# Four attention blocks on eight cores: first loads spread over two queues, context ahead of x, one filler product at the keys

## The edit

ScalarE's queue now carries x of slot 0, the small columns, and context and x of slot 1. SyncE's queue keeps slot 0's context and all weights, and the keys' weights are a transfer of their own (256 KB), apart from the queries'. In slot 0 the context is scaled ahead of the squares of x, and ScalarE empties the transposed context ahead of scaling its half of x. Ahead of slot 0's keys there is one unread product, not four.

```diff
-WEIGHTS_OF = {"k": "kq0", "q": "kq0", "v": "v0", ...
+WEIGHTS_OF = {"k": "k0", "q": "q0", "v": "v0", ...
 ORDER = [
-    "cnorm.0.0 xnorm.0.0 cscale.0.0 xscale.0.0 cT.0.0@0 xT.0.0@2 k.0.0@1 masks.0.0 km.0.0 marksT.0.0@4 q.0.0@6 "
+    "cnorm.0.0 cscale.0.0 xnorm.0.0 cT.0.0@0 xscale.0.0 xT.0.0@2 k.0.0@1 masks.0.0 km.0.0 marksT.0.0@4 q.0.0@6 "
...
         @block.sync
-            def load_slot(s):
-
-                sp.dma_start(CX[s][:, :], ctx[s]).then_inc(ctx_loaded[s], 16)
-                sp.dma_start(X[s][:, :, :], x[s].rearrange("(t p) c -> p t c", p=P)).then_inc(x_loaded[s], 16)
-
-            load_slot(0)
-            at = offsets["k0"][0]
-            sp.dma_start(W[:, at:at + 6 * D].rearrange("p (j n) -> p j n", j=3)[:, 0:3:2, :],
-                         wall[:, at:at + 6 * D].rearrange("p (j n) -> p j n", j=3)[:, 0:3:2, :]).then_inc(weights_in["kq0"], 16)
+            sp.dma_start(CX[0][:, :], ctx[0]).then_inc(ctx_loaded[0], 16)
+            load("k0", "k0")
+            load("q0", "q0")
             sp.wait_ge(marks_cleared, 1)
             sp.dma_start(MROW[0:P:32, :], mask...).then_inc(marks_loaded, 16)
             sp.dma_start(IDX[:, :], idx...).then_inc(idx_loaded, 16)
-            load_slot(1)
             load("v0", "v0")
...
         @block.scalar
+            act.dma_start(X[0][:, :, :], X_OF[0]).then_inc(x_loaded[0], 16)
+            act.dma_start(COLS[:, :], cols).then_inc(cols_in, 16)
             act.wait_ge(ones_ready, 1)
             act.activation(WARM[:, :], ONEF[:, :], ACT.Exp)
-            act.dma_start(COLS[:, :], cols).then_inc(cols_in, 16)
+            act.dma_start(CX[1][:, :], ctx[1]).then_inc(ctx_loaded[1], 16)
+            act.dma_start(X[1][:, :, :], X_OF[1]).then_inc(x_loaded[1], 16)
...
         @block.tensor
                 if st.name == "k" and s == 0:
-                    unread(bank(st)[:, 0:P], 4)
+                    unread(bank(st)[:, 0:P], 1)
```

More of the change, by code:

```diff
@@ L58 @@
 READERS = {"0": [("OUT", "0", 0)], "1": [("OUT", "1", 0)], "S": [("OUT", "S", 0)], "V3": [("v3", "3", 0), ("v3", "3", 1)]}
-WEIGHTS_OF = {"k": "kq0", "q": "kq0", "v": "v0", "v3": "V3", "k3": "K3", "q3": "Q3", "OUT3": "O3", "f1": "F1", "f2": "F2"}
+WEIGHTS_OF = {"k": "k0", "q": "q0", "v": "v0", "v3": "V3", "k3": "K3", "q3": "Q3", "OUT3": "O3", "f1": "F1", "f2": "F2"}
 ROWS = ["g_out", "g1", "b1", "g2", "b2", "b_ff2", "g3", "b3"]
@@ L335, in build @@
         PS = stack.enter_context(nc.psum_tensor("PS", [P, BANKS, 512], F32))
-        weights_in = {n: sem(f"weights_in_{n}") for n in [blk for blk, _ in BLOCK_WIDTHS] + ["kq0", "v0", *FOLLOWS]}
+        weights_in = {n: sem(f"weights_in_{n}") for n in [blk for blk, _ in BLOCK_WIDTHS] + ["k0", "q0", "v0", *FOLLOWS]}
         cols_in, rows_in, rows8_in = sem("cols_in"), sem("rows_in"), sem("rows8_in")
@@ L416, in build @@
         TABLE = [ROWS_OF_BOTH[r * 6 * D:(r + NROWS) * 6 * D] for r in FIRST_ROW]
+        X_OF = [x[s].rearrange("(t p) c -> p t c", p=P) for s in range(B)]
         block = stack.enter_context(nc.Block())
```

## The computation

```python
# x (16,256,256), ctx (16,120,256), idx (16,256) ints in 0..63, mask (16,120); H = 16 heads, D = 256
def L0(query, context, mask, Wq, Wk, Wv, Wo, g_q, g_c, g_out):
    q, c = rmsnorm(query, g_q), rmsnorm(context, g_c)         # x * rsqrt(mean(x*x) + eps) * g
    scores = heads(q @ Wq) @ heads(c @ Wk).T * 16 ** -0.5     # masked by mask
    return rmsnorm(query + merge(softmax(scores) @ heads(c @ Wv)) @ Wo, g_out)
# L1: relu(scores)^2 attention of each token over the 3 context rows around its idx; residual
# L2: causal self attention, attention over the context, feed-forward of 1024; three layernorms
# L3: 16 heads of 64 over the context (keys and values), then layernorm of out + input
x = L0(x, ctx, mask, ...); x = L1(x, ctx, idx, ...); x = L2(ctx, x, ...); x = L3(x, ctx, ctx, ...)
```

## Baseline

| | before |
|---|---|
| median of 3 runs | 226.8 us (226.26 to 227.04) |
| profiled execution, its own time | 227.71 us |
| span of its slowest core, which the profile shows | 225.7 us |
| granted clock of the eight cores | 0.989 to 1.000 |
| PE, DVE, ACT, POOL busy | 93%, 62%, 50%, 26% |
| chain that ended last, by engine | PE 60%, DVE 22%, DMA 7%, issue 4%, ACT 3% |

### Its profile

One profiled execution on the slowest core, in us unless ns is written; L12 is line 12 of the kernel. 1 busy time (PEld: TensorE's weight loads), 2 busy tenths in 40 slices (PEclk: granted clock), 3 DMA queues, 4 the chain that ended last, 5 costly groups with the idle time before them and its releaser, 6 DMA issues.

```text
span 225.7 us, 5002 instructions; the slowest of 8 cores (221.7 to 225.7 us)
## 1 busy us (share of the span) xinstructions
PE 209.4 (93%) x1983; PEld 161.7 (72%) x1983; DVE 140.4 (62%) x287; ACT 113.1 (50%) x323; POOL 58.2 (26%) x128
## 2 busy tenths in 40 slices
PE   5899999999998898979889999999999999999991
PEld 5788557687745467757665778867888888788780
DVE  5328464979999898485887873147247533567133
ACT  3756556663331114638327033432459578998700
POOL 3122730642000113536721113623500050000020
PEclk9999999999999999999999999999999999999999
DMA  5999926674308724757005000000000000000002
GB/s 99 286 282 336 349 109 201 206 277 142 87 0 213 131 99 75 106 55 210 3 1 189 0 3 0 3 0 0 4 0 0 0 3 0 0 4 0 3 2 91
DMA packets 26176, 20.13 MB, mean 89 GB/s; under 512 B 20718, under 2 KB 23130, under 8 KB 24874
## 3 DMA queue, kind: packets, MB, share of 16 engines
q1 hardware_dynamic: 25434, 16.67, 27.3%
q0 software_dynamic: 576, 3.15, 4.2%
q10 hardware_dynamic: 144, 0.01, 0.0%
HBM read 16.73 MB, written 3.09 MB: 88 GB/s over the span
## 4 chain that ended last, share of the span: by engine, by line
PE 60%; DVE 22%; DMA 7%; issue 4%; ACT 3%; POOL 2%; SPq 1%; POOLq 0%; DVEq 0%
PE PS L1061 17%; PE PS L1376 11%; DVE MX L910 5%; PE PS L1286 4%; DMA US<-scratch,ROW 4%; PE PS L1041 4%; PE PS L1257 4%; PE PS L1310 3%; PE PS L1301 3%; DVE US L886 3%; PE PS L1356 2%; PE PS L1119 2%; DMA X<-x 2%; DVE W1S L925 2%; DVE PT L923 2%
## 5 line engine op out<-in xcount | busy, mean ns | idle before, releaser
L910 DVE TENSOR_REDUCE MX<-PS 128x8 f32<-128x960 f32 (+2 forms) x32 | 32.1, 1047 | 12.8 <-PE PS L1200 6.6
L1061 PE MATMUL PS<-XT,W 128*128 128x256 f32 x144 | 33.3, 383 | 0.0
L1061 PEld LDWEIGHTS PS<-XT,W 128*128 128x128 f32 x144 | 26.6, 190 | 4.4 <-issue 0.6
L1376 PE MATMUL PS<-W,WIDE 128*128 128x256 f32 x128 | 28.7, 381 | 0.0
L1376 PEld LDWEIGHTS PS<-W,WIDE 128*128 128x128 f32 x128 | 24.0, 190 | 3.6 <-ACT WIDE L752 0.4
L596 POOL TENSOR_TENSOR RSTD<-VAR,NHALF 128x2 f32<-128x2 f32 (+1 forms) x10 | 6.5, 657 | 73.3 <-DVE VAR L1018 73.3
L785 ACT ACTIVATE US<-PS,NM 128x120 f32<-128x120 f32 x64 | 22.5, 425 | 3.6 <-DVE NM L917 3.6
L1061 PE MATMUL PS<-W,XT 128*128 128x256 f32 (+1 forms) x64 | 19.4, 441 | 0.5 <-ACT XT L696 0.5
L917 DVE TENSOR_REDUCE NM<-PS 128x4 f32<-128x480 f32 x16 | 9.6, 650 | 14.5 <-PE PS L1257 14.5
L1286 PE MATMUL PS<-US 32*120 32x256 f32 (+2 forms) x256 | 16.3, 368 | 1.5 <-ACT MXT L756 0.6
L1041 PE MATMUL PS<-W,CTS 128*120 128x256 f32 (+1 forms) x48 | 17.3, 489 | 0.0
(11 more groups left out here) (165 smaller groups left out, 382.2 us busy)
## 6 DMA issues: line engine op xcount, KB each, us to landing
W<-wall SPq DMA_DIRECT2D x9, 1024.0 KB, 10.0
scratch<-WIDE SPq DMA_DIRECT2D x6, 240.0 KB, 3.4
ROW<-rows SPq DMA_DIRECT2D x1, 1024.0 KB, 13.4
X<-x SPq DMA_DIRECT2D x2, 256.0 KB, 6.1
W<-wall SPq DMA_DIRECT2D x1, 512.0 KB, 7.2
W<-wall SPq DMA_DIRECT2D x2, 256.0 KB, 8.8
scratch<-WIDE SPq DMA_DIRECT2D x2, 256.0 KB, 2.7
VS<-scratch SPq DMA_DIRECT2D x4, 128.0 KB, 4.8
```

What stands on the lines that cost most here:

```text
L910: dve.tensor_reduce(dst, src, AX.X, ALU.max, negate=True).then_inc(d_empty[s], 1)
L1061: ins = pe.matmul(out, lhs[k], rhs[k], start=(k == 0), stop=(k == 1))
L1376: ins = pe.matmul(b[:, 0:D], WIDE[s][:, k * T + i * P:k * T + (i + 1) * P], w[:, k, :], start=(k == 0), stop=(k == 7))
```

## Expected

Slot 0's x was taken to set the early pace, then TensorE's chain of products; 1.28 us saved less 0.2 us lost gave about 1.1 us gained, so 225.7 us, range 224.7 to 227.3 us.

## Measured

Run time stayed within half a per cent, up by 0.44%.

| | before | after |
|---|---|---|
| median | 226.82 us (21 runs) | 227.80 us (21 runs, 226.80 to 228.66) |
| ratio to before | | 1.0044, 95% interval 1.0031 to 1.0057 |
| profiled execution, its own time | 227.71 us | 227.16 us |
| span of its slowest core | 225.7 us | 225.5 us |
| mean span of its eight cores | 223.5 us | 224.1 us |

The change made the kernel 0.44% slower, about 1.0 us. The two profiled executions hide this if only their slowest cores are read: that of before was a long one for its kernel (227.71 against a median of 226.82) and that of after a short one (227.16 against 227.80). The means of the eight cores differ the right way. Ratios here, and mean spans over timed executions, are taken over fast executions alone, and a ratio is not the quotient of the two medians beside it, from which it differs by up to 0.2%.

A forecast was written before the change was run, and what follows sets the result against it.

The forecast's parts named there:

- A sooner first product reaches the end nearly whole: TensorE goes from product to product until the gathered table's store at 34.78 us, so an earlier start is kept nearly whole.
- Three unread products less give 1.28 us: On TensorE ahead of slot 0's keys: removing three of four unread products saves three quarters of 1.71 us, 1.28 us.
- x gains nothing from its own queue: Slot 0's x transfer is issued some 0.5 us sooner but shares engines, and ScalarE scales context first: no gain for its norm.
- The keys find their operand and weights ready: At slot 0's keys: context's factor ready at 5.55 us, 256 KB of weights right behind the context, so no new wait.
- The new order costs 0.2 us: ScalarE empties the turned context before scaling its half of x, which may end near 8.9 us, not 8.73: 0.2 us lost.
- The strongest way to the other side: Slot 0's x lands a microsecond or more late, TensorE's clock may drop: about 227.7 us; slower by over 0.3% given 0.13.

## Afterwards

### Why the prediction was wrong

The prediction said 225.7 us, about 1.1 us faster; the kernel took 227.8 us, 0.44% slower.

**The main cause is the new order on ScalarE.** The kernel after with only slot 0's old order put back took 224.76 us, ratio 0.9937 to before, where the whole change has 1.0044: the order costs 1.0044 / 0.9937, or 1.1%, about 2.4 us (3.0 us by the two medians, 2.1 us by the mean span of the cores). The same order put onto the new queues with four unread products cost 1.3% (ratio 1.0069 against 0.9937). ScalarE runs its steps in order. With the context's scaling ahead of x's squares, the squares wait until GpSimd has made the context's factor, about 2.1 us after the context has landed, on every core; they start at 6.15 us on the mean of the cores, where they start at 4.50 us with the old order and the same queues. With the turned context emptied ahead of x's scaling, ScalarE's half of x comes 0.57 us behind VectorE's (8.70 against 8.13 us), and TensorE needs both halves; it transposes x at 9.29 us, against 7.32 us with the old order, and the first scores come later by the same 2.0 us (14.39 against 12.41). With x's scaling alone put back ahead of emptying the turned context the ratio was 1.0003, so each part has about half of the loss. The cost grows with the queues: on the old ones, where x came later and the context sooner, the new order had a ratio of only 1.0023 (interval 0.9999 to 1.0048).

Not taken apart is how much of this a slower TensorE adds on the slowest cores. With the new order TensorE is idle for 1.5 to 1.9 us before x's transposes on every core, and keys and queries then took 1.34 and 2.30 us on the mean, against 1.08 and 1.99 us with the old order; no run fills that gap with unread products.

Point by point:

- *A sooner first product reaches the end nearly whole.* Right, to within 0.9 us a core. The span less the start of slot 0's first scores was 209.4 to 210.3 us on all cores of all eight kernels profiled. But the first product is not all: between keys and scores a gain can still be lost, as the next step shows.
- *Three unread products less give 1.28 us.* This step failed too. Taking them out alone gave a ratio of 1.0017 (0.9983 to 1.0051), and with the new queues and the old order 0.9937 with four of them and 0.9937 with one; by the mean span of the cores it is worth nothing on the old queues (223.0 us either way) and 0.4 to 0.5 us on the new ones. The 1.28 us were read on core 0, where the four products took 1.71 us in the chain of waits and 1.92 us in TensorE's timeline; on four other cores they took 1.06 us, on the mean of the eight 1.47 us. Keys did start 1.0 us sooner on the mean (8.81 against 9.81 us), but with the first scores only 0.6 us of it was left in the profiled execution. Part of it went into waits further on: slot 0's scores stand behind the transposes of slot 1's context, which wait for slot 1's x (0.17 and 0.66 us on two cores with one unread product alone, 0.19 to 1.02 us on four cores with the new queues as well). Part of it went where two cores ran keys and queries at the lower granted clock (1.92 and 2.65 us on one of them, against 1.05 and 1.99 us); before the change such a dip fell mostly on x's transposes and the unread products. How much each part took isn't shown.
- *x gains nothing from its own queue.* Missed: the sum put this at nothing, and with the new queues alone x's squares started 0.64 us sooner on the mean (4.51 against 5.15 us), the latest core by 1.3 us (4.89 against 6.21 us), and the kernel was 0.63% faster. The metric takes the slowest core, and the cores came out more even: over the timed executions the slowest core's span fell by 1.0 us on average (224.5 to 223.5), the mean span by 0.4 us.
- *The keys find their operand and weights ready.* Right: with the change TensorE shows no wait before the keys on any core.
- *The new order costs 0.2 us.* This step failed and turned the sign: it cost about 2.4 us. The sum took the context's factor (5.55 us) and x's landing (6.2 us) from core 0, where the context had landed at 3.9 us and x latest of all cores, so that the context's scaling seemed to fit into a free gap. On four other cores x had landed by 4.3 to 4.7 us. Nor did the sum let the context land late with x's transfer beside it: its squares went from 3.13 to 4.03 us on the mean, and the factor moved with it.
- *The strongest way to the other side* was x landing a microsecond or more late on shared engines, with a lower clock after it, 227.7 us. A microsecond late against 1.1 us gained makes only about 226.7 us; the rest had no term of its own. The time was nearly met, by luck and another mechanism: x did not land late (with the same queues and the old order its squares start by 4.85 us on every core), it was held in ScalarE's queue behind the context. Its other part, TensorE left idle and then slow, did occur on some cores: see the clock below.

The Trainium skill, DMA: Bandwidth & Descriptors, "Issuing engines are not separate DMA queues", says that transfers issued from ScalarE, SyncE or GpSimd end up on the same 16 DMA engines and interleave. The trace agrees so far as x came sooner while the context came later: with the new queues alone x's squares gained 0.64 us and the context's lost 0.80 us.

Left open: which transfer delays the context, and which part of the new queues gave the 0.63%. x's own queue, the weights of keys and queries as two transfers, and slot 1's loads on ScalarE's queue were changed together, and no run took them apart.

### What to carry to other kernels

Read what lands when on every core before an in-order engine is reordered: the slowest core of one execution may be one on which the new order costs little, as on core 0 here, where x landed at 6.2 us, while on four others it had landed by 4.7 us. On an in-order engine a step that waits for another engine's answer belongs behind work that is already there, not ahead of it: here x's squares, which with the old order start by 4.85 us on every core, stood behind a wait that ended at 5.7 us on the mean. Slot 1 has the reverse case: its context's scaling stands behind the squares of an x that lands late. A change of several parts should be timed in parts: here a gain of 0.6% (the queues) was hidden under a loss of 1.1% (the order).

### What the runs showed of the hardware that was not expected

With the new queues the traffic started more slowly. The rate of the DMA engines on core 4, from 0 to 8 us in 40 slices of 0.2 us, in the kernel before, where context and x are issued by SyncE at 0.79 and 1.31 us:

```profile
GB/s 0 0 0 0 0 0 0 0 0 200 231 202 233 164 230 374 307 169 154 133 184 113 102 102 215 220 215 210 271 221 193 115 92 116 138 169 277 318 342 358
```

and in the kernel after, where both are issued at 0.79 us by two engines:

```profile
GB/s 0 0 0 0 0 0 0 0 0 159 15 15 26 118 364 379 374 384 415 364 399 236 279 123 118 92 82 157 196 201 247 256 242 262 207 164 220 179 225 220
```

Both begin at 1.8 us, but with two queues the rate falls to 15 to 118 GB/s from 2.0 to 2.8 us, and then holds 364 to 415 GB/s until 4 us, more than before. Over all eight cores the mean rate from 1.8 to 2.8 us was 131 to 206 GB/s before and 20 to 92 after, from 2.8 to 4.0 us 153 to 270 before and 294 to 380 after. The first transfer lands later (the context's squares start at 3.85 against 2.92 us on this core), while x, by the kernels with new queues and old order, lands sooner. The slow start isn't the whole reason: with the new queues, the old order and one unread product core 4 had 192 GB/s from 1.8 to 2.8 us, and its context's squares still started at 3.82 us. Why the start is slow isn't shown by a run.

The speed of TensorE in the first microseconds differs from core to core within one execution. In the kernel after, TensorE's timeline of core 7:

```profile
9.27 0.66 PE L1116 MATMUL PS<-ID,XN 128*128 128x128 f32 x4 [1.88 <-ACT XN L811]
...
9.99 1.27 PE L1038 MATMUL PS<-CTS,W 128*128 128x120 f32 x8
...
11.59 3.21 PE L1058 MATMUL PS<-XT,W 128*128 128x256 f32 x8
```

with the windows of that core:

```profile
10.00:11.50 1.50, 1.50 (x13) 1.29 (x11) 0.02 (x1) 1.35 (x5) 0.20 (x1) 0.73 1.01 332
11.50:14.70 3.20, 3.20 (x11) 2.61 (x11) 1.28 (x6) 1.74 (x7) 1.58 (x3) 0.59 0.99 305
```

and the timeline of core 5, in whose windows the granted clock was 1.00 throughout:

```profile
9.40 1.12 PE L1116 MATMUL PS<-ID,XN 128*128 128x128 f32 x4 [1.48 <-ACT XN L811]
...
10.73 1.90 PE L1038 MATMUL PS<-CTS,W 128*128 128x120 f32 x8
...
12.96 2.17 PE L1058 MATMUL PS<-XT,W 128*128 128x256 f32 x8
```

Both cores had left TensorE idle for over a microsecond before x's transposes; so had core 0 (1.65 us), where the transposes took 0.66 us and the keys 1.05 us. On core 7 the granted clock lay at its lower level, 1.2 of 2.4 GHz, for most of the queries, which took 3.21 us instead of 1.99. On core 5 transposes and keys took 1.7 and 1.8 times as long as on core 0 with no dip in the granted clock, so that column alone doesn't tell at which speed TensorE runs. The kernel before shows it too: the four unread products took 1.92 us on core 0 at a granted clock of 1.00, and 1.91 us on core 1 at 0.50. The Trainium skill, TensorE: Matmul & The Clock Gate, "Part 1: The HAM clock gate", has two clock levels, 1.2 and 2.4 GHz, with the lower one after idling; the durations on core 5 agree with it, while the idle time alone doesn't separate core 5 from core 0.
